# Writing the exponentials of an attention kernel to SBUF and splitting their low halves between GpSimd and VectorE

## The chip, the cores and the metric

The kernel runs on one core of a Trainium2 chip. The metric is the device time of one execution in microseconds, lower being better. Every time below is of that kind, or a stretch of one profiled execution.

## The reference

One layer of cross attention and a layer of gated experts, in float32, for 2 batches of 512 latents of width 1024 and a context of 1024 tokens each:

```
q = rms_norm((ln(x) @ Wq) by head)     32 heads of 128
k = rms_norm((kv @ Wk) by head)        8 heads, kv = context and latents, 1536 tokens
v = kv @ Wv                            8 heads
probs = softmax(q k^T / sqrt(128))     each key head serves 4 query heads
x = x + (probs @ v) @ Wo
x = x + experts(ln(x))
```

To keep float32 accuracy, every product is made from halves: an operand is split into a high part, which is its rounding to a short format, and a low part, which is what the rounding left, and three matmuls add high by high, high by low and low by high.

## The kernel before

The first stage (to about 905 us of the profiled execution) makes k, q and v and stores them. The last stage (from about 2340 us) makes the experts. The change touches the stage between them, the function `attention`.

**Units of work.** The loop `run(k)` runs for the 8 key heads, k = 0 to 7, and once more (k = 8) to empty the pipeline. One pass has 96 slots. In each slot TensorE makes one tile of scores (three matmuls at L51 to L53: 128 queries by 512 keys in `ps_s`), in five of six slots a part of 2 or 3 matmuls of the output projection (L1074, `ps_m`, one unit of 12 matmuls in 6 slots), and one step of probabilities by values (three matmuls, `ps_o`). Three score tiles are a top: 128 queries by all 1536 keys. A pass has 32 tops; four tops are a head of 512 queries, numbered n; four heads are one batch, so a batch of one key head is 16 tops or 48 slots, b = 0 first.

**A top t.** `ps_s` has two places, t % 2. VectorE takes the largest of each tile (L1168) and joins them (L1199); ScalarE makes the exponentials of the whole top in place in PSUM (L1123) with their sum, scales the sum (L1126); VectorE inverts it (L1180); ScalarE writes the high half floats `p16` in two pieces, 512 and 1024 keys (L1133, one after the other); VectorE makes the low ones in the same two pieces, `low` (L1160), from `ps_s` and `p16`. SyncE's queue then issues two transposes (L926), high and low, into `pt16`, from which the product by the values reads. TensorE's tile of scores of top t waits until the low halves of top t - 2 are written: the first tile for the first piece, the other two for both. The last top of a batch takes its tiles in the order 1, 2, 0, so its first tile waits for both pieces:

```python
pe.wait_ge(s_lo, tops(k, t - 2, 2) - (1 if c == 0 else 0))
```

**Orders written out by hand.** Each engine walks the slots in order and has work there by fixed lags. For top t, TensorE's tiles are at slots 12 + 3t to 14 + 3t; the exponential is at slot 15 + 3t, the high halves at 16 + 3t, the low ones at 16 + 3t, the transposes at 17 + 3t and 18 + 3t. In VectorE's slot 16 + 3t stand, in this order: largest of tile 0 of top t + 1, inversion for t, largest of tile 1, first low piece of t, in every second top an addition to `acc` (L1194), largest of tile 2, join, second low piece of t. Head n's product by the values runs on TensorE from slot 30 + 12n; its result is copied (`oraw`, L1118) and its high part made (L1142) by ScalarE at slot 42 + 12n.

**GpSimd** has three kinds of jobs, also in slot order: halves of the values (three instructions, L1003, L1006, L1008) at slots 18, 22, 26, 66, 70, 74; the low part of a head's result (`o_lo`, L1013) at slot 43 + 12n, so at 67 for head 2 and 79 for head 3; halves of a piece of Wo (L1023, L1026) at slots 58, 64, 70, 76, 82, 88, 94 and 4.

**The output projection** of a batch starts on TensorE in slot 81 for b = 0 and in slot 33 of the next pass for b = 1. In that slot, after the score tile, TensorE waits for the batch's four `o_lo` and only then goes on, in order, with everything else:

```python
if u == 0:
    pe.wait_ge(s_olo, heads(k, v // N_WO * GRP + GRP - 1))
```

Of the kernel before, what the change touches and what calls it, by code (L numbers as in the profile page):

```python
# [25 lines left out]
P = 128  # L26
# [12 lines left out]
CW = 512  # L39
# [619 lines left out]
class Loads:  # L659
# [8 lines left out]
    def __init__(self, nc, ctx, kq16, v16, v_raw, arena_b, k_s, v_s, q_s):  # L668
        def sem(name):
            return ctx.enter_context(nc.semaphore(name))  # L670

        cuts = [0]

        def take(arena, n):
            cuts[0] += n
            return arena[:, cuts[0] - n:cuts[0]]

        nk = 2 * (self.NC + 1) * CW
        self.k16 = kq16[:, 0:nk].rearrange("p (l c t) -> p l c t", l=2, t=CW)
        self.q16 = kq16[:, nk:nk + 4 * SQ].rearrange("p (r l q) -> p r l q", r=2, l=2)  # L680
        self.v16 = v16[:, :].rearrange("p (b l t d) -> p b l t d", b=NB, l=2, t=KT)
        self.v_raw = v_raw[:, :].rearrange("p (t d) -> p t d", t=KT)
        cuts[0] = 0
        self.o_lo = take(arena_b, NB * GRP * SQ).rearrange("p (b h q) -> p b h q", b=NB, h=GRP)
        self.o_first = take(arena_b, 2 * SQ).rearrange("p (h q) -> p h q", h=2)
        self.k_s, self.v_s, self.q_s = k_s, v_s, q_s
        self.s_k = [sem(f"l_k{c}") for c in range(self.NC)]
        self.s_v = [sem(f"l_v{m}") for m in range(self.NV)]
        self.s_q = [sem(f"l_q{r}") for r in range(2)]
        self.s_ehi = sem("a_ehi")  # L690
        self.s_elo = sem("a_elo")
# [27 lines left out]
            self.value(eng, 0, 0, m)  # L719


def attention(nc, sems, stores, banks, small, score_scale, spread, loads, wo, x, wr_t, acc, ident, p16, stage, hgw, norm, s_wr):

# [29 lines left out]
    with ExitStack() as ctx:  # L755
# [35 lines left out]
        s_ri = sem("b_ri")  # L791
        s_hi = sem("b_hi")
        s_lo = sem("b_lo")
        s_thi = [sem("b_thi0"), sem("b_thi1")]
        s_tlo = [sem("b_tlo0"), sem("b_tlo1")]
        s_vsc = sem("b_vsc")
# [116 lines left out]
        def sync(sp):  # L913
# [5 lines left out]
            def turn(k, t, half, ready, done):  # L919

                n, i = t // QT, t % QT
                sp.wait_ge(s_pv, tiles(k, (n - 2) * KT + KT - 1))
                sp.sem_inc(s_carry, 1)
                sp.wait_ge(ready, tops(k, t, 2))
                sp.sem_inc(s_carry, 1)
                sp.dma_start(pt16[:, n % 2, half * KT:(half + 1) * KT, i * P:(i + 1) * P],  # L926
                             p16[:, t % 2, half, :], transpose=True).then_inc(done[t % 2], 16)
# [55 lines left out]
        def gpsimd(pool):  # L983
            pool.sem_inc(s_wlo, 2 * GRP)
            pool.sem_inc(s_whi, 2 * GRP)
            pool.sem_inc(s_olo, HB)
            stores_done(pool)

            def run(k):
                for s in slots(k):  # L990
                    for b in range(NB):
                        m, rest = divmod(s - b * HALF - LAG_CONV, V_CHUNK)
                        if rest or m not in range(loads.NV) or not exists(k, b * HALF):
                            continue
                        chunk = slice(m * V_CHUNK, (m + 1) * V_CHUNK)
                        raw = v_raw[:, chunk, :].rearrange("p t d -> p (t d)")
                        hi, lo = (v16[:, b, h, chunk, :].rearrange("p t d -> p (t d)") for h in range(2))
                        if k == 0 and m == 0:
                            spread.ready(pool, b)
                        pool.wait_ge(loads.s_v[m], 16 * (k * NB + b + 1))  # L1000
                        if k > 0:
                            pool.wait_ge(s_pv, tiles(k, (b + 1) * HALF - BODY - 1))
                        nc.gpsimd.tensor_scalar(raw, raw, spread.vr[:, b:b + 1], 1.0, ALU.mult, ALU.mult)\  # L1003
                            .then_inc(s_vsc, 1)
                        pool.wait_ge(s_vsc, values(k, b, m))
                        nc.gpsimd.tensor_scalar(hi, raw, 1.0, 1.0, ALU.mult, ALU.mult).then_inc(s_vhi, 1)  # L1006
                        pool.wait_ge(s_vhi, values(k, b, m))
                        nc.gpsimd.tensor_tensor(lo, raw, hi, ALU.subtract).then_inc(s_vlo, 1)  # L1008
# [24 lines left out]
        def tensor(pe):  # L1033
# [4 lines left out]
            def run(k):  # L1038
                for s in slots(k):
                    y = s - LAG_S  # L1040
                    if exists(k, y):
# [5 lines left out]
                            pe.wait_ge(loads.s_q[r], k * (8 * HB) + 16 * (n // 2 + 1))  # L1047
                        if i == 0 and n % GRP == 0:
                            pe.wait_ge(loads.s_k[c], k * (16 * NB) + 16 * (n // GRP + 1))
                        pe.wait_ge(s_lo, tops(k, t - 2, 2) - (1 if c == 0 else 0))  # L1050
                        if isinstance(k, int) and k == 0 and t < 2:
                            pe.wait_ge(loads.s_ehi, banks[t * NCH + c])
                            pe.wait_ge(loads.s_elo, banks[t * NCH + c])
# [45 lines left out]
        def scalar(act):  # L1099
# [9 lines left out]
            def run(k):  # L1109
                for s in slots(k):  # L1110
# [8 lines left out]
                    t = at(k, s, LAG_EXP, NCH)  # L1119
                    if t is not None:  # L1120
                        act.wait_ge(s_nm, tops(k, t))
                        whole = ps_s[:, t % 2, :, :].rearrange("p c q -> p (c q)")
                        nc.scalar.activation(whole, whole, ACT.Exp, bias=nm[:, t % 2:t % 2 + 1],  # L1123
                                             scale=exp_scale, accum_out=rs[:, t % 2, 0:1]).then_inc(s_exp, 1)
                        act.wait_ge(s_exp, tops(k, t))
                        nc.scalar.activation(rs[:, t % 2, 1:2], rs[:, t % 2, 0:1], ACT.Copy, scale=1.0 / SCALE)\  # L1126
# [2 lines left out]
                    if t is not None:  # L1129
                        act.wait_ge(s_ri, tops(k, t))  # L1130
                        act.wait_ge(s_thi[t % 2], turned(k, t - 2))
                        for part in (slice(0, 1), slice(1, NCH)):
                            nc.scalar.activation(p16[:, t % 2, 0, part.start * CW:part.stop * CW],  # L1133
                                                 ps_s[:, t % 2, part, :].rearrange("p c q -> p (c q)"), ACT.Copy,
                                                 scale=ri[:, t % 2:t % 2 + 1]).then_inc(s_hi, 1)
                    n = at(k, s, LAG_O)
                    if n is not None:
# [14 lines left out]
        def vector(dve):  # L1152
# [6 lines left out]
            def low(k, t, part):  # L1159
                nc.vector.scalar_tensor_tensor(  # L1160
                    p16[:, t % 2, 1, part.start * CW:part.stop * CW],
                    ps_s[:, t % 2, part, :].rearrange("p c q -> p (c q)"), ri[:, t % 2:t % 2 + 1],
                    p16[:, t % 2, 0, part.start * CW:part.stop * CW], ALU.mult, ALU.subtract).then_inc(s_lo, 1)

            def largest(k, t, i):
# [5 lines left out]
            def run(k):  # L1171
                for s in slots(k):
# [4 lines left out]
                        largest(k, ahead, 0)  # L1177
                    if t is not None:
                        dve.wait_ge(s_rs, tops(k, t))
                        nc.vector.reciprocal(ri[:, t % 2:t % 2 + 1], rs[:, t % 2, 1:2]).then_inc(s_ri, 1)  # L1180
                    if ahead is not None:
                        largest(k, ahead, 1)
# [17 lines left out]
                                                ALU.min, accum_out=nm[:, ahead % 2:ahead % 2 + 1]).then_inc(s_nm, 1)  # L1200
                    if t is not None:
                        dve.wait_ge(s_hi, tops(k, t, 2))
                        low(k, t, slice(1, NCH))
                    if last_units(k) and s in NORM_AT:
                        if NORM_AT[s] == 0:
                            dve.wait_ge(s_pv, tiles(k, -KT - 1))
# [296 lines left out]
def cross_attention_and_experts(nc, x, ctx_t, w_kvq, q_norm, k_norm, wo, a_t, b_r, wr_t, out):  # L1503
# [5 lines left out]
    with ExitStack() as outer:  # L1509
        ident = outer.enter_context(nc.sbuf_tensor("ident", [P, P], F32))  # L1510
        with ExitStack() as early:
# [2 lines left out]
            v_raw = early.enter_context(nc.sbuf_tensor("v_raw", [P, KT * DH], F32))  # L1514
            vx_all = early.enter_context(nc.sbuf_tensor("vx_all1", [P, P], F32))
        arena_a = outer.enter_context(nc.sbuf_tensor("arena_a", [P, DC * SC], F32R))
        arena_b = outer.enter_context(nc.sbuf_tensor("arena_b", [P, DC * SC], F32R))
        rows = outer.enter_context(nc.sbuf_tensor("rows", [P, 2 * SK], F32))
        stage = rows[:, 0:2 * D].rearrange("p (r d) -> p r d", r=2)
# [10 lines left out]
        with ExitStack() as ctx:  # L1530
# [1 line left out]
            hgw = rows[:, 2 * D:3 * D].rearrange("p (r q) -> p r q", r=2)  # L1532
            norm = TokenNorm(nc, ctx, acc, arena_a, ident)
            s_wr = ctx.enter_context(nc.semaphore("c_wr"))
            second = attention(nc, outer, stores, banks, small, score_scale, spread, loads, wo, x_rows, wr_t, acc, ident, p16,
                               stage, hgw, norm, s_wr)
            with nc.Block() as block:
                @block.sync
# [51 lines left out]
```

## Time and profile before

| what | value |
|---|---|
| median of 3 runs | 2595.99 us (2592.84 to 2597.29) |
| the profiled execution, its own time | 2594.34 us |
| its span, from first to last instruction | 2592.6 us |
| granted TensorE clock, mean | 0.993 of full speed |
| TensorE busy | 2482.5 us, 96% of the span |
| VectorE busy | 1657.4 us, 64% |
| ScalarE busy | 1335.6 us, 52% |
| GpSimd busy | 513.6 us, 20% |

A row of the trace gives the start of an instruction, its duration, the engine (PE is TensorE's matmuls, DVE VectorE, ACT ScalarE, POOL GpSimd, SPq SyncE's queue of transfers), the line of the kernel, the operation and its operands; the brackets tell how long the engine stood idle before it and what ended that. Matmuls overlap, so a busy TensorE can still be slowed.

### The profile page before, as it was taken

What the parts mean: (1) busy time and instruction counts of PE and PEld (TensorE: products, weight loads), DVE (VectorE), ACT (ScalarE), POOL (GpSimd) and SP (SyncE); (2) the same over time, 40 slices, a digit from 0 to 9 for tenths busy, and PEclk for the clock granted to TensorE, in tenths of its full rate; (3) what the DMA queues carried; (4) which work ended last, traced back from release to release, by engine and by line L of the source; (5) the groups of instructions that cost most, each with busy time, mean ns of one, the idle gap of its engine ahead of it and who ended that gap; (6) DMA issues with size and microseconds to landing.
All of it is one profiled execution on the core that took longest, in us unless ns stands there. A gap on an engine that the chain in (4) does not pass through costs nothing. (4 is left out here: it accounts for less than half of the span.)

```text
span 2592.6 us, 31646 instructions
## 1 busy us (share of the span) xinstructions
PE 2482.5 (96%) x10944; PEld 1577.8 (61%) x10944; DVE 1657.4 (64%) x3125; ACT 1335.6 (52%) x1998; POOL 513.6 (20%) x488
## 2 busy tenths in 40 slices
PE   7999999999999968999999999999999999998999
PEld 6888888888888723444444444444444444446777
DVE  6421366535551178778778887887887788774742
ACT  4321344334441167666667666766666676662210
POOL 1210022222220013203213122132032131221421
PEclk9999999999999989999999999999999999999999
DMA  7642499657882289989999899899899999982411
GB/s 219 161 118 81 98 240 219 156 129 160 194 198 62 81 196 217 186 173 184 179 187 185 173 191 186 163 197 189 167 194 183 180 180 179 190 168 64 129 53 38
DMA packets 1169312, 417.90 MB, mean 161 GB/s; under 512 B 1046784, under 2 KB 1125120, under 8 KB 1169152
## 3 DMA queue, kind: packets, MB, share of 16 engines
q1 hardware_dynamic: 1022944, 369.59, 67.9%
q10 hardware_dynamic: 146208, 46.29, 7.1%
q8 instruction: 87, 1.43, 0.2%
q14 instruction: 73, 0.60, 0.1%
HBM read 138.94 MB, written 46.14 MB: 71 GB/s over the span
## 5 line engine op out<-in xcount | busy, mean ns | idle before, releaser
L1168 DVE TENSOR_REDUCE small<-ps_s 128x1 f32<-128x512 f32 x768 | 526.5, 686 | 140.2 <-PE ps_s L53 134.9
L1123 ACT ACTIVATE ps_s<-ps_s,small 128x1536 f32<-128x1536 f32 x256 | 410.3, 1603 | 278.6 <-DVE small L1199 278.6
L1160 DVE SCALAR_TENSOR_TENSOR rows<-ps_s,small,rows 128x512 f16<-128x512 f32 (+1 forms) x512 | 519.3, 1014 | 37.9 <-ACT rows L1133 21.0
L1133 ACT ACTIVATE rows<-ps_s,small 128x512 f16<-128x512 f32 (+1 forms) x512 | 432.1, 894 | 65.2 <-DVE small L1180 56.6
L51 PE MATMUL ps_s<-kq 128*128 128x512 f16 x768 | 295.3, 385 | 75.9 <-DVE rows L1160 72.0
L51 PE MATMUL ps_o<-pt,v 128*128 128x512 f16 x768 | 298.9, 389 | 4.2 <-DMA pt<-rows 4.2
L51 PE MATMUL ps_u<-w_hi,kvx_hi 128*128 128x512 f32 x768 | 299.1, 389 | 0.0
L53 PE MATMUL ps_u<-w_hi,kvx_lo 128*128 128x512 f32 x768 | 298.8, 389 | 0.0
L52 PE MATMUL ps_u<-w_lo,kvx_hi 128*128 128x512 f32 x768 | 298.8, 389 | 0.0
L52 PE MATMUL ps_s<-kq 128*128 128x512 f16 x768 | 294.5, 383 | 0.0
L53 PE MATMUL ps_s<-kq 128*128 128x512 f16 x768 | 294.4, 383 | 0.0
L52 PE MATMUL ps_o<-pt,v 128*128 128x512 f16 x768 | 291.9, 380 | 0.0
L53 PE MATMUL ps_o<-pt,v 128*128 128x512 f16 x768 | 291.8, 380 | 0.0
L1074 PE MATMUL ps_m<-wo_hi,arena_b 128*128 128x512 f32 x624 | 273.1, 470 | 2.2 <-DVE acc L1194 2.0
L286 POOL TENSOR_TENSOR rows<-kn,rows 128x512 f16<-128x512 f32 x112 | 134.3, 1199 | 642.3 <-ACT rows L391 642.3
L51 PE MATMUL ps_u<-w_hi,arena_a 128*128 128x512 f32 x512 | 204.1, 399 | 14.5 <-DVE arena_b L424 14.5
L385 ACT ACTIVATE kn<-ps_u 128x512 f32<-128x512 f32 x112 | 66.8, 596 | 289.5 <-PE ps_u L53 288.3
L444 DVE TENSOR_REDUCE ss<-kn 128x4 f32<-128x512 f32 x112 | 76.7, 685 | 216.7 <-ACT kn L385 216.6
L52 PE MATMUL ps_u<-w_lo,arena_a 128*128 128x512 f32 x512 | 203.4, 397 | 0.0
L53 PE MATMUL ps_u<-w_hi,arena_b 128*128 128x512 f32 x512 | 203.4, 397 | 0.0
L51 PEld LDWEIGHTS ps_s<-kq 128*128 128x128 f16 x768 | 75.2, 98 | 204.7 <-DVE rows L1160 115.2
L51 PEld LDWEIGHTS ps_o<-pt,v 128*128 128x128 f16 x768 | 74.5, 97 | 190.5 <-issue 155.2
(153 smaller groups left out, 3764.2 us busy)
## 6 DMA issues: line engine op xcount, KB each, us to landing
stage_a<-in_w_kvq SPq DMA_DIRECT2D x48, 1024.0 KB, 5.7
q_s<-t ACTq DMA_DIRECT2D x128, 128.0 KB, 4.3
kq<-q_s SPq DMA_DIRECT2D x64, 256.0 KB, 3.3
w_raw<-in_wo SPq DMA_DIRECT2D x64, 256.0 KB, 3.6
k_s<-t ACTq DMA_DIRECT2D x96, 128.0 KB, 2.2
v_s<-e_v ACTq DMA_DIRECT2D x48, 256.0 KB, 2.3
kq<-k_s SPq DMA_DIRECT2D x48, 256.0 KB, 3.6
v_raw<-v_s SPq DMA_DIRECT2D x48, 256.0 KB, 3.5
```

The source lines that it names most:

```text
L51: nc.tensor.matmul(out, w_hi, x_hi, start=start, stop=False)
L52: nc.tensor.matmul(out, w_hi, x_lo, start=False, stop=False)
L53: return nc.tensor.matmul(out, w_lo, x_hi, start=False, stop=stop)
L286: nc.gpsimd.tensor_tensor(n16[:, n % 2, 1, :], kn[:, n % 2, :], n16[:, n % 2, 0, :], ALU.subtract)\
L385: nc.scalar.activation(kn[:, n % 2, :], ps_u[:, s % RU, :], ACT.Square).then_inc(s_sq, 1)
L444: nc.vector.tensor_reduce(ss[:, n % 2, 0, :], kn[:, n % 2, :].rearrange("p (h d) -> p h d", h=HPC), AX.X, ALU.add).then_inc(s_ssum, 1)
L1074: last = nc.tensor.matmul(wo_bank(k, b, u), o_half[:, qs], w_half[:, h, ws], start=z == 0, stop=z == NP - 1)
L1123: nc.scalar.activation(whole, whole, ACT.Exp, bias=nm[:, t % 2:t % 2 + 1], scale=exp_scale, accum_out=rs[:, t % 2, 0:1]).then_inc(s_exp, 1)
L1133: nc.scalar.activation(p16[:, t % 2, 0, part.start * CW:part.stop * CW], ps_s[:, t % 2, part, :].rearrange("p c q -> p (c q)"), ACT.Copy, ...
L1160: nc.vector.scalar_tensor_tensor(p16[:, t % 2, 1, part.start * CW:part.stop * CW], ps_s[:, t % 2, part, :].rearrange("p c q -> p (c q)"), ...
L1168: nc.vector.reduce_max(mx[:, t % 2, i:i + 1], ps_s[:, t % 2, chunks(t // QT, t % QT)[i], :], AX.X)\
```

## The change

The exponentials of a top go to a new buffer `e32` in SBUF (two places of 1536 floats, in space at the start of `arena_b`), and ScalarE's high halves and VectorE's low ones read it there. TensorE's tiles of top t wait only for the exponential of top t - 2. VectorE makes the low halves of the first 1024 keys in two pieces of 512; those of the last 512 keys are made by GpSimd, at slot 16 + 3t ahead of its other jobs, in two instructions: a product in place in `e32`, then the subtraction of the high half. The exponential of top t waits for all readers of `e32` of top t - 2, the low transpose also for GpSimd's piece. Cut to its core:

```diff
-        cuts[0] = 0
+        cuts[0] = 2 * SK
@@ SyncE's queue, turn()
                 sp.wait_ge(ready, tops(k, t, 2))
+                if half:
+                    sp.wait_ge(s_plo, tops(k, t))
@@ GpSimd, at the head of each slot
+                    t = at(k, s, LAG_LO, NCH)
+                    if t is not None:
+                        last = e32[:, t % 2, NCH - 1, :]
+                        cols = slice((NCH - 1) * CW, NCH * CW)
+                        pool.wait_ge(s_hi, tops(k, t, 2))
+                        nc.gpsimd.tensor_scalar(last, last, ri[:, t % 2:t % 2 + 1], 1.0, ALU.mult, ALU.mult)\
+                            .then_inc(s_pn, 1)
+                        pool.wait_ge(s_pn, tops(k, t))
+                        pool.wait_ge(s_tlo[t % 2], turned(k, t - 2))
+                        nc.gpsimd.tensor_tensor(p16[:, t % 2, 1, cols], last, p16[:, t % 2, 0, cols], ALU.subtract)\
+                            .then_inc(s_plo, 1)
@@ TensorE
-                        pe.wait_ge(s_lo, tops(k, t - 2, 2) - (1 if c == 0 else 0))
+                        pe.wait_ge(s_exp, tops(k, t - 2))
@@ ScalarE
-                        whole = ps_s[:, t % 2, :, :].rearrange("p c q -> p (c q)")
-                        nc.scalar.activation(whole, whole, ACT.Exp, bias=nm[:, t % 2:t % 2 + 1],
+                        act.wait_ge(s_lo, tops(k, t - 2, 2))
+                        act.wait_ge(s_plo, tops(k, t - 2))
+                        act.wait_ge(s_hi, tops(k, t - 2, 2))
+                        nc.scalar.activation(e32[:, t % 2, :, :].rearrange("p c q -> p (c q)"),
+                                             ps_s[:, t % 2, :, :].rearrange("p c q -> p (c q)"), ACT.Exp, bias=nm[:, t % 2:t % 2 + 1],
...
-                                                 ps_s[:, t % 2, part, :].rearrange("p c q -> p (c q)"), ACT.Copy,
+                                                 e32[:, t % 2, part, :].rearrange("p c q -> p (c q)"), ACT.Copy,
@@ VectorE, low() reads e32 as well
+                        dve.wait_ge(s_pn, tops(k, t - 2))
                         nc.vector.reciprocal(ri[:, t % 2:t % 2 + 1], rs[:, t % 2, 1:2]).then_inc(s_ri, 1)
...
-                        low(k, t, slice(1, NCH))
+                        low(k, t, slice(1, NCH - 1))
```

## Rows read from the trace of the kernel before

**Rows 1.** Busy time by engine, 1200 to 2340 us: us, PE, PEld, DVE, ACT, POOL, PEclk, DMA share, GB/s.

```profile
1200.00:2340.00 1140.00, 1096.56 (x4887) 546.68 (x4886) 912.94 (x1727) 785.32 (x1118) 251.98 (x263) 1.00 0.93 182
```

**Rows 2.** TensorE's waits, 1040 to 2340 us: total, times, longest.

```profile
PE ps_s L51 <- DVE rows L1160: 47.1, 58, 2.3
```

**Rows 3.** Order of time, TensorE, one of the short waits.

```profile
1565.56 0.39 PE L51 MATMUL ps_s<-kq 128*128 128x512 f16 x1 [0.31 <-DVE rows L1160]
1565.78 0.38 PE L52 MATMUL ps_s<-kq 128*128 128x512 f16 x1
```

**Rows 4.** Order of time: exponentials of tops 16, 17 and 21, k = 3.

```profile
1531.28 1.60 ACT L1123 ACTIVATE ps_s<-ps_s,small 128x1536 f32<-128x1536 f32 x1 [1.53 <-DVE small L1199]
1533.46 1.69 ACT L1133 ACTIVATE rows<-ps_s,small 128x512 f16<-128x512 f32 x2 [0.23 <-DVE small L1180]
1537.23 1.60 ACT L1123 ACTIVATE ps_s<-ps_s,small 128x1536 f32<-128x1536 f32 x1
1559.02 1.60 ACT L1123 ACTIVATE ps_s<-ps_s,small 128x1536 f32<-128x1536 f32 x1
```

**Rows 5.** Order of time: top 21 and the start of the output projection, slots 77 to 81.

```profile
1558.43 0.69 ACT L1118 ACTIVATE oraw<-ps_o,vo 128x512 f32<-128x512 f32 x1 [1.51 <-PE ps_o L53]
1559.35 0.39 PE L51 MATMUL ps_o<-pt,v 128*128 128x512 f16 x1
1560.88 0.61 ACT L1142 ACTIVATE o_rest<-oraw 128x512 fp32r<-128x512 f32 x1
1561.40 1.67 ACT L1133 ACTIVATE rows<-ps_s,small 128x512 f16<-128x512 f32 x2
1561.57 1.27 POOL L1013 TENSOR_TENSOR arena_b<-oraw,o_rest 128x512 fp32r<-128x512 f32 x1 [4.12 <-ACT o_rest L1142]
1562.10 0.75 DVE L1160 SCALAR_TENSOR_TENSOR rows<-ps_s,small,rows 128x512 f16<-128x512 f32 x1 [0.34 <-ACT rows L1133]
1563.59 0.77 PE L1074 MATMUL ps_m<-wo_hi,arena_b 128*128 128x512 f32 x2
1564.22 1.28 DVE L1160 SCALAR_TENSOR_TENSOR rows<-ps_s,small,rows 128x1024 f16<-128x1024 f32 x1
```

**Rows 6.** Groups by line and form: count, busy us, mean ns, idle before.

```profile
L1160 DVE SCALAR_TENSOR_TENSOR rows<-ps_s,small,rows 128x512 f16<-128x512 f32 x256 | 191.6, 748 | 37.9 <-ACT rows L1133 21.0 <-DMA pt<-rows 9.2
L1026 POOL TENSOR_TENSOR wo_lo<-w_raw,wo_hi 128x512 fp32r<-128x512 f32 x64 | 81.8, 1278 | 5.3
L1008 POOL TENSOR_TENSOR v<-v_raw,v 128x512 f16<-128x512 f32 x48 | 55.6, 1159 | 4.0
L1023 POOL TENSOR_SCALAR wo_hi<-w_raw 128x512 fp32r<-128x512 f32 x64 | 39.7, 620 | 329.9 <-DMA w_raw<-in_wo 329.9
L1003 POOL TENSOR_SCALAR v_raw<-v_raw,vr 128x512 f32<-128x512 f32 x48 | 33.4, 695 | 137.5 <-DMA v_s<-e_v 130.2 <-DMA v_raw<-v_s 7.4
L1006 POOL TENSOR_SCALAR v<-v_raw 128x512 f16<-128x512 f32 x48 | 29.7, 619 | 4.0
...
L1322 POOL TENSOR_SCALAR a_hi<-rows 128x1024 fp32r<-128x1024 f32 x16 | 17.2, 1076 | 119.2 <-PE ps_h L53 81.7 <-DMA rows<-in_a_t 37.5
```

**Rows 7.** Order of time in the experts' stage: VectorE and GpSimd together.

```profile
2419.65 1.46 DVE L1490 TENSOR_TENSOR arena_b<-rows,arena_b 128x512 fp32r<-128x512 f32 x1 [0.70 <-ACT arena_b L1415]
2420.53 1.49 POOL L1322 TENSOR_SCALAR a_hi<-rows 128x1024 fp32r<-128x1024 f32 x1
2439.04 2.40 POOL L1324 TENSOR_TENSOR a_lo<-rows,a_hi 128x1024 fp32r<-128x1024 f32 x1
2439.17 2.82 DVE L1490 TENSOR_TENSOR arena_b<-rows,arena_b 128x512 fp32r<-128x512 f32 x1 [0.70 <-ACT arena_b L1415]
2540.34 0.69 DVE L1490 TENSOR_TENSOR arena_b<-rows,arena_b 128x512 fp32r<-128x512 f32 x1 [0.70 <-ACT arena_b L1415]
```

**Rows 8.** The transposed tile, 1520 to 1565 us: us from issue to landing.

```profile
DMA to landing us min/median/max: 3.6/4.0/6.4
```

**Rows 9.** Busy time in the 6 us behind the long wait at 1609 us, columns as Rows 1.

```profile
1609.11:1615.11 6.00, 6.00 (x20) 3.03 (x21) 2.11 (x4) 2.40 (x5) 1.15 (x1) 0.72 0.86 194
```

More of the change, by code:

```diff
@@ L719, in first, with attention @@
             self.value(eng, 0, 0, m)
-def attention(nc, sems, stores, banks, small, score_scale, spread, loads, wo, x, wr_t, acc, ident, p16, stage, hgw, norm, s_wr):
+def attention(nc, sems, stores, banks, small, score_scale, spread, e32, loads, wo, x, wr_t, acc, ident, p16, stage, hgw, norm, s_wr):
     NCH = SK // CW
@@ L793, in attention @@
         s_lo = sem("b_lo")
+        s_pn = sem("b_pn")
+        s_plo = sem("b_plo")
         s_thi = [sem("b_thi0"), sem("b_thi1")]
@@ L986, in gpsimd @@
             pool.sem_inc(s_olo, HB)
+            pool.sem_inc(s_pn, TOPS)
+            pool.sem_inc(s_plo, TOPS)
             stores_done(pool)
@@ L1161, in low @@
                     p16[:, t % 2, 1, part.start * CW:part.stop * CW],
-                    ps_s[:, t % 2, part, :].rearrange("p c q -> p (c q)"), ri[:, t % 2:t % 2 + 1],
+                    e32[:, t % 2, part, :].rearrange("p c q -> p (c q)"), ri[:, t % 2:t % 2 + 1],
                     p16[:, t % 2, 0, part.start * CW:part.stop * CW], ALU.mult, ALU.subtract).then_inc(s_lo, 1)
@@ L1516, in cross_attention_and_experts @@
         arena_a = outer.enter_context(nc.sbuf_tensor("arena_a", [P, DC * SC], F32R))
+        with ExitStack() as early:
+            e32 = early.enter_context(nc.sbuf_tensor("e32", [P, 2, SK // CW, CW], F32))
         arena_b = outer.enter_context(nc.sbuf_tensor("arena_b", [P, DC * SC], F32R))
@@ L1534, in cross_attention_and_experts @@
             s_wr = ctx.enter_context(nc.semaphore("c_wr"))
-            second = attention(nc, outer, stores, banks, small, score_scale, spread, loads, wo, x_rows, wr_t, acc, ident, p16,
+            second = attention(nc, outer, stores, banks, small, score_scale, spread, e32, loads, wo, x_rows, wr_t, acc, ident, p16,
                                stage, hgw, norm, s_wr)
```

## The prediction, on record before the changed kernel ran

> **What bounds the kernel now.** I read the busy shares by stretch first, then TensorE's waits, then one pass in order of time. From 1200 to 2340 us TensorE is busy 1096.6 of 1140 us, VectorE 912.9, ScalarE 785.3 and GpSimd only 252.0 [rows 1]. So TensorE sets the time of this stage, and what the change can win is what TensorE waits for. From 1040 to 2340 us that is one thing: 58 waits, 47.1 us, of a score tile for VectorE's low halves [rows 2]. In order of time they are 15 waits of about 2.3 us, the longest, where the last top of a batch starts with tile 1, and 43 of 0.3 us, one every fourth top elsewhere (15 x 2.3 + 43 x 0.3 = 47). A wait costs a little more than its idle time: a matmul counts as busy for 0.38 us, yet the next starts 0.22 us behind it [rows 3]. With 0.165 us more for each of the 58, the waits cost 47.1 + 9.6 = **56.7 us**. From top 17 to top 21 the exponentials are 21.79 us apart with one short wait of 0.31 + 0.165 us among them [rows 3, 4], so TensorE's own work is (21.79 - 0.47) / 4 = 5.33 us per top.
>
> **What the change removes.** A score tile now needs only the exponential of two tops before. That ends 1.6 us behind its start; the low pieces of top 21 start 3.1 and 5.2 us behind it, and the second takes 1.28 us [rows 4, 5]. The old wait ended 6.5 us after the exponential's start, the new one at 1.6 us, some 5 us earlier against waits of at most 2.3 us, so all 58 go: -56.7 us. VectorE's second piece shrinks from 1.28 to 0.75 us [rows 5, 6]. I give that nothing: it lies under the next exponential, and TensorE no longer waits for it.
>
> **ScalarE** reads and writes SBUF in place of PSUM. Nearest rows: 0.61 us for 512 columns out of SBUF without a scale per row, 0.69 us out of PSUM with one [rows 5]. I take nothing, with 0.1 us per top as the other end; it would lie under ScalarE's own waits (1.53 us before top 16 [rows 4]).
>
> **What it adds to GpSimd, and who is behind it.** Per top a product (0.70 us, the form of L1003) and a subtraction into half floats (1.16 us, L1008) [rows 6], 0.08 us between them for the semaphore: 1.94 us. In all 256 x 1.94 = 497 us on an engine that was idle 78% of the stage [rows 1]. By the mean it fits: 5.33 us per top hold 1.94 plus the old 252.0 / 1140 x 5.33 = 1.18. But GpSimd works in order, and its new piece must wait until both high pieces of its top are written, 4.07 us after the exponential's start (1561.40 + 1.67 against 1559.02 [rows 4, 5]). Before, `o_lo` of a batch's last head ran as soon as its high part stood, at 1561.57 to 1562.84, and TensorE wanted it at 1563.7 [rows 5]. Now the low piece of top 21 stands ahead of it in the same slot 79 (for b = 1, top 5 in slot 31), and TensorE stands in slot 81 with everything else behind.
>
> For **b = 1**: high pieces end at 1563.07, + 0.05 + 1.94, + 1.27 for `o_lo`, + 0.05: 1566.4, so TensorE waits 2.7 us. To that comes the next point.
>
> **VectorE and GpSimd together.** VectorE's low halves so far read one tile from PSUM. From now on they read two from SBUF. The one place of the trace where VectorE does such an instruction beside GpSimd is the experts' stage. Alone, L1490 takes 0.69 us; started 0.13 us behind an instruction of GpSimd of 2.40 us it takes 2.82 us, that is the 2.27 us that GpSimd had left and 0.55 more [rows 7]. The other way round a product of GpSimd whose mean is 1.08 us took 1.49 us when VectorE had been waiting ahead of it [rows 6, 7]. They go one after the other, and the one that waits gets the next turn. The Trainium skill (GPSIMD Engine Reference, Key points) says that GpSimd shares its SBUF interfaces with VectorE and contends with VectorE instructions that have two SBUF inputs. The trace agrees, with its 2.82 us. So each low piece of VectorE that meets GpSimd holds it 0.55 us. At b = 1 the second piece of top 21's counterpart (due 5.2 us after the exponential) waits under GpSimd's subtraction and goes ahead of `o_lo`: 2.7 + 0.55 = **3.2 us** of wait.
>
> For **b = 0** GpSimd comes to slot 79 with a queue. From the end of the high pieces of top 16 (1533.46 + 1.69 = 1535.15 [rows 4]) it must do, in order: low 16, Wo (slot 64), values (66), low 17, `o_lo` of head 2 (67), low 18, values and Wo (70), low 19, values (74), low 20, Wo (76), low 21, `o_lo` of head 3 (79). With rows 6: 6 low pieces x 1.94 = 11.6; 3 of Wo x (0.62 + 1.28 + 0.08) = 5.9; 3 of values x (0.70 + 0.62 + 1.16 + 0.16) = 7.9; 2 of `o_lo` x 1.27 = 2.5. Sum 28.0 us. In between VectorE has 11 low pieces (the second of top 16 to the second of top 21), x 0.55 = 6.1. Together 34.1, with 0.4 for starts that miss each other 34.5, so until 1569.6. TensorE wants it at 1563.7, less the short wait of 0.47 that has gone: 1563.2. **6.4 us** of wait. A part of it falls earlier: the low transposes of top 19 go about 3.5 us later, and need 4.0 us to land [rows 8], so the product by the values of slot 78 (1559.35 [rows 5]) waits some 2 us; that is within the 6.4, since it moves TensorE's arrival at slot 81.
>
> There are 8 starts of the kind b = 0 and 7 of b = 1 that still have low pieces ahead of them: 8 x 6.4 + 7 x 3.2 = **73.6 us**.
>
> **The clock.** Behind 4 of the 15 long waits (1071, 1162, 1609, 2056 us) the granted clock over the next 6 us is 0.72 to 0.73 and 1.00 behind the others; a stretch of those runs at the 1.2 GHz level, and 0.28 x 6 = 1.7 us are lost each time [rows 9]. The new waits are longer and, with slot 78, 23. I take 3 more such stretches: +5 us; ends 0 and 19 x 1.7 = 32.
>
> **The fill** (905 to 1040 us) is set by the chain of the exponentials and stays: 0, with 3 us either way as its ends (some 25 tops by 0.1 us).
>
> **Sum**, against the profiled execution's 2594.3 us: -56.7 + 73.6 + 5 = +22, 2616. The median of the runs is 1.7 us above that execution, so **2618 us**.
>
> **Rivals.**
>
> *GpSimd keeps up* (faster). Were there no turns between the two engines, b = 0 has 28.0 us of jobs from 1535.15, ready at 1563.2, and then the low piece of top 21 and `o_lo` alone set it, 2.7 us as for b = 1: 15 x 2.7 = 41, so 2594.3 - 56.7 + 41 + 1.7 = 2580. For it: the operand from `e32` might be read otherwise than L1490's. Against it: the rows show the turns plainly, with two SBUF operands on each side [rows 7]. It decides from where the queue's waits at b = 0 stay under 4.3 us ((56.7 - 22.4) / 8). Chance 0.16.
>
> *It comes out even.* The queue is worked off partly in gaps that I do not see and the b = 0 wait is about 4 us, no more slow stretches: 2594.3 - 56.7 + 32 + 22.4 + 1.7 = 2594. Chance 0.10.
>
> *VectorE's low pieces themselves get slower.* Each piece of 512 takes as long as 1024 do now, 1.28 us in place of 0.75 [rows 5, 6]. Then GpSimd is held 0.53 us longer 11 times per b = 0 and once per b = 1: 8 x 5.8 + 7 x 0.5 = 50 more, 2668. For it: no instruction of this form with two SBUF tensors is in the trace. Against it: L1490, a plain subtraction with two of them, takes 0.69 us for 512 [rows 7], one pass. The Trainium skill (Vector Engine (DVE) Microarchitecture Reference, Points that are easy to get wrong) says that this family of instruction with two SBUF sources other than bf16 halves its throughput, which is this rival. Chance 0.08.
>
> *The new wait is hidden anyway* is not among them: TensorE waits in its own order at slot 81, and only an engine change could avoid it.
>
> **Chances and range.** My case 0.66, its own range 2600 to 2636 (b = 0 waits of 5 to 8 us, 0 to 8 more slow stretches). With the rivals the range for 8 in 10 is 2580 to 2645. A measurement of this kernel can tell 0.2%, 5 us. Faster by more: the first rival and the edge of the second, 0.18; within: 0.10; slower: 0.72.
>
> **What would show it.** In the changed profile: no waits of `ps_s` for L1160; TensorE's matmuls of `ps_m` waiting on GpSimd's L1013 15 times, in pairs of about 3 and 4 to 6 us; 8 waits of `ps_o` for the transposed tile; low pieces of VectorE between 0.75 and 2 us long, by whether GpSimd runs, and GpSimd's subtraction above 1.16 us; GpSimd busy near 1000 us. I am wrong if the low pieces keep 0.75 us throughout, if `ps_m` waits under 2 us, or if the exponentials fall behind TensorE in every top, which would make the chain of the softmax the bound.

## The result and the profile after

The changed kernel takes 2645.5 us (median of 4 runs, 2635.6 to 2647.8) against 2595.1 for the kernel before: a ratio of 1.0184, with a 95% interval of 1.0168 to 1.0201. The forecast was 2618. The direction was right and the size was not: the loss is 50 us, not 22, and the time is half a microsecond outside the range.

The profiled execution took 2647.8 us. Its line numbers have moved: L1142 is the exponential, L1153 the high halves, L1180 VectorE's low ones, L1002 and L1006 GpSimd's product and subtraction, L1030 `o_lo`, L1091 the output projection, L930 the transposes. Busy time in 1200 to 2340 us of the kernel after, columns as [rows 1]:

```profile
1200.00:2340.00 1140.00, 1076.43 (x4720) 533.60 (x4718) 888.11 (x1673) 773.64 (x1081) 690.39 (x661) 0.98 0.90 176
```

GpSimd rose from 252 to 690 us, and TensorE does fewer matmuls in the same time (4720 against 4887). What it waits for, kernel after, 1040 to 2340 us (total, times, longest), which answers to [rows 2]:

```profile
PE ps_m L1091 <- POOL arena_b L1030: 36.6, 14, 3.0
PE ps_s L51 <- DMA kq<-k_s: 19.3, 14, 2.6
PE ps_o L51 <- DMA pt<-rows: 10.8, 8, 2.2
PE ps_m L1091 <- DVE acc L1215: 2.1, 7, 0.4
```

The wait for VectorE's low halves, 47.1 us before, is gone. Four others stand there; of these the kernel before had in the same stretch one of 2.0 us for an addition, after its last exponential, and one of 0.5 us for a transposed tile. In order of time, kernel after, the start at b = 1:

```profile
1496.56 1.75 ACT L1153 ACTIVATE rows<-e,small 128x512 f16<-128x512 f32 x2
1498.41 0.69 POOL L1002 TENSOR_SCALAR e<-e,small 128x512 f32<-128x512 f32 x1 [2.96 <-ACT rows L1153]
1499.18 1.15 POOL L1006 TENSOR_TENSOR rows<-e,rows 128x512 f16<-128x512 f32 x1
1499.43 1.46 DVE L1180 SCALAR_TENSOR_TENSOR rows<-e,small,rows 128x512 f16<-128x512 f32 x1
1500.30 1.71 POOL L1030 TENSOR_TENSOR arena_b<-oraw,o_rest 128x512 fp32r<-128x512 f32 x1
1502.06 0.50 PE L1091 MATMUL ps_m<-wo_hi,o_rest 128*128 128x512 f32 x1 [3.00 <-POOL arena_b L1030]
```

It is the forecast chain: high pieces, GpSimd's pair, then `o_lo` with VectorE's piece let in ahead of it, and TensorE standing for 3.00 us, seven times. At b = 0 it waits for a transposed tile and then for `o_lo`:

```profile
1402.07 0.38 PE L51 MATMUL ps_o<-pt,v 128*128 128x512 f16 x1 [1.42 <-DMA pt<-rows]
1407.23 1.71 POOL L1030 TENSOR_TENSOR arena_b<-oraw,o_rest 128x512 fp32r<-128x512 f32 x1
1409.00 0.74 PE L1091 MATMUL ps_m<-wo_hi,arena_b 128*128 128x512 f32 x2 [2.41 <-POOL arena_b L1030]
```

The wait that the forecast had not is the one for keys, at slots 61 and 109. Kernel after, order of time:

```profile
1267.71 1.46 DVE L1180 SCALAR_TENSOR_TENSOR rows<-e,small,rows 128x512 f16<-128x512 f32 x1
1271.68 0.44 SPq L697 DMA_DIRECT2D kq<-k_s  x1
1276.15 0.39 PE L51 MATMUL ps_s<-kq 128*128 128x512 f16 x1 [1.88 <-DMA kq<-k_s]
```

SyncE's queue issues, in order, the low transpose of the last top but two of the batch, a load of values, and then the load of the next keys for tile 1. The first waits for the low halves. Before, TensorE stood at slot 57 for those same low halves, so queue and TensorE left that point together. Now TensorE walks past it, and the load comes late for it.

The groups of the kernel after (columns as [rows 6]) show the two engines holding each other:

```profile
L1180 DVE SCALAR_TENSOR_TENSOR rows<-e,small,rows 128x512 f16<-128x512 f32 x512 | 520.9, 1017 | 51.6 <-ACT rows L1153 38.5 <-DMA pt<-rows 12.5
L1006 POOL TENSOR_TENSOR rows<-e,rows 128x512 f16<-128x512 f32 x256 | 319.1, 1247 | 21.4
L1002 POOL TENSOR_SCALAR e<-e,small 128x512 f32<-128x512 f32 x256 | 197.4, 771 | 689.6 <-ACT rows L1153 689.5
L1030 POOL TENSOR_TENSOR arena_b<-oraw,o_rest 128x512 fp32r<-128x512 f32 x48 | 78.3, 1632 | 20.2 <-ACT o_rest L1162 20.2
```

VectorE's piece of 512 has a mean of 1017 ns against 748 [rows 6]: of the 512 pieces 219 ran free in about 0.75 us, and 293 began under an instruction of GpSimd and lasted what that had left plus 0.54 us. GpSimd's forms of 0.70, 1.16 and 1.27 us have means of 0.77, 1.25 and 1.63.

The clock behind two waits of the kernel after, 2.41 and 3.00 us long:

```profile
1409.00:1415.00 6.00, 6.00 (x27) 3.23 (x28) 3.77 (x7) 2.37 (x3) 3.82 (x4) 1.00 0.70 132
1502.06:1508.06 6.00, 6.00 (x20) 3.09 (x20) 1.39 (x3) 1.44 (x2) 1.85 (x2) 0.72 0.69 131
```

After 3.00 us of standing, a part of the next 6 us runs at the 1.2 GHz level, and 20 matmuls are done where 27 were. It is so behind 6 of the 7 waits of b = 1, behind 4 of the 7 of b = 0, and behind 3 of the 14 for keys (2.0 to 2.6 us long). Summed as (1 - granted clock) x time, from the first matmul of the output projection to the last exponential, the kernel after loses 22.2 us and the kernel before 6.8 us.

Between the two kernels the 53.4 us of the profiled executions fall into three stretches: to the first matmul of the output projection ("the fill") 1026.2 before and 1040.1 after, +13.9; from there to the last exponential ("the steady part") 1305.0 and 1341.7, +36.7; behind it +2.9, where the kernel after loses 3.4 us of clock and the kernel before nothing. The sum over the steady part comes out near: -56.7, plus the four waits 68.8, plus 43 x 0.165 = 7.1 for their surroundings, plus 15.4 of clock = +34.6.

In the fill the clock differs too. Kernel before and kernel after, 905 to 1040 us, columns as [rows 1]:

```profile
905.00:1040.00 135.00, 102.62 (x425) 41.50 (x426) 105.69 (x209) 95.73 (x137) 30.72 (x34) 0.92 0.97 205
905.00:1040.00 135.00, 93.67 (x363) 37.51 (x363) 90.93 (x188) 87.20 (x122) 77.92 (x74) 0.82 0.87 189
```

From 905 us to the end of the fill (1 - clock) x time is 10.2 us before and 23.9 after. That is as large as the whole growth of the fill. In the steady part the slow stretches followed long waits; whether here they are a cause apart from the waits is not shown.

### The profile page after: what moved, and what is told of

Its sections match the earlier page's. It is cut to its first block and busy times, and to the rows that moved or that the text cites. A ratio compares the mean times of both kernels' runs of the same rounds, so it can differ in the third digit from the quotient of the medians.

```text
span 2646.0 us, 33184 instructions
## 1 busy us (share of the span) xinstructions
PE 2505.5 (95%) x10944; PEld 1588.6 (60%) x10944; DVE 1655.8 (63%) x3125; ACT 1353.6 (51%) x1998; POOL 1081.7 (41%) x1000
## 5 line engine op out<-in xcount | busy, mean ns | idle before, releaser
L1142 ACT ACTIVATE e<-ps_s,small 128x1536 f32<-128x1536 f32 x256 | 417.5, 1631 | 338.6 <-DVE small L1220 335.8
L1180 DVE SCALAR_TENSOR_TENSOR rows<-e,small,rows 128x512 f16<-128x512 f32 x512 | 520.9, 1017 | 51.6 <-ACT rows L1153 38.5
L1153 ACT ACTIVATE rows<-e,small 128x512 f16<-128x512 f32 (+1 forms) x512 | 449.9, 926 | 57.5 <-DVE small L1201 45.6
L1002 POOL TENSOR_SCALAR e<-e,small 128x512 f32<-128x512 f32 x256 | 197.4, 771 | 689.6 <-ACT rows L1153 689.5
L51 PE MATMUL ps_s<-kq 128*128 128x512 f16 x768 | 298.2, 388 | 43.9 <-DMA kq<-k_s 22.2
L51 PE MATMUL ps_o<-pt,v 128*128 128x512 f16 x768 | 302.9, 394 | 27.5 <-DMA pt<-rows 27.5
L1006 POOL TENSOR_TENSOR rows<-e,rows 128x512 f16<-128x512 f32 x256 | 319.1, 1247 | 21.4
L53 PE MATMUL ps_o<-pt,v 128*128 128x512 f16 x768 | 297.0, 387 | 0.0
L52 PE MATMUL ps_o<-pt,v 128*128 128x512 f16 x768 | 296.3, 386 | 0.0
L1091 PE MATMUL ps_m<-wo_hi,arena_b 128*128 128x512 f32 x624 | 274.6, 473 | 17.8 <-POOL arena_b L1030 15.6
L1091 PE MATMUL ps_m<-wo_hi,o_rest 128*128 128x512 f32 x368 | 190.1, 517 | 23.1 <-POOL arena_b L1030 21.0
```

The source lines that it names most:

```text
L51: nc.tensor.matmul(out, w_hi, x_hi, start=start, stop=False)
L52: nc.tensor.matmul(out, w_hi, x_lo, start=False, stop=False)
L53: return nc.tensor.matmul(out, w_lo, x_hi, start=False, stop=stop)
L1002: nc.gpsimd.tensor_scalar(last, last, ri[:, t % 2:t % 2 + 1], 1.0, ALU.mult, ALU.mult)\
L1006: nc.gpsimd.tensor_tensor(p16[:, t % 2, 1, cols], last, p16[:, t % 2, 0, cols], ALU.subtract)\
L1091: last = nc.tensor.matmul(wo_bank(k, b, u), o_half[:, qs], w_half[:, h, ws], start=z == 0, stop=z == NP - 1)
```

## The experiments

All are compared with the kernel before on the same chip. Fill and steady part are those of the profiled execution, which can differ between runs of one kernel by a few microseconds.

| label | time, us | ratio, 95% interval | fill | steady |
|---|---|---|---|---|
| (before) | 2595 to 2597 | 1 | 1026.2 | 1305.0 |
| (after) | 2645.5 | 1.0184, 1.0168 to 1.0201 | 1040.1 | 1341.7 |
| sbuf | 2587.5 | 0.9963, 0.9949 to 0.9976 | 1030.2 | 1287.6 |
| olo_first | 2602.5 | 1.0022, 1.0012 to 1.0031 | 1039.2 | 1295.9 |
| dve_k0 | 2638.0 | 1.0157, 1.0142 to 1.0173 | 1033.2 | 1338.6 |
| psum_low | 2713.5 | 1.0444, 1.0426 to 1.0461 | 1043.0 | 1408.0 |
| after_key | 2632.2 | 1.0137, 1.0123 to 1.0151 | 1041.3 | 1326.9 |
| sbuf_key | 2581.5 | 0.9942, 0.9930 to 0.9955 | 1032.9 | 1281.2 |
| olo_key | 2596.9 | 1.0000, 0.9991 to 1.0009 | 1040.0 | 1290.8 |
| half | 2605.4 | 1.0031, 1.0017 to 1.0045 | 1035.3 | 1307.4 |
| before_key | 2602.9 | 1.0021, 1.0012 to 1.0030 | 1029.7 | 1304.2 |
| sbuf_key2 | 2574.5 | 0.9914, 0.9900 to 0.9927 | 1034.4 | 1273.1 |
| sbuf_key_add | 2549.1 | 0.9816, 0.9803 to 0.9829 | 1033.2 | 1247.4 |
| split_best | 2568.2 | 0.9888, 0.9875 to 0.9902 | 1039.1 | 1264.6 |

### sbuf: the exponentials in SBUF alone

```diff
-                        nc.gpsimd.tensor_scalar(last, last, ri[:, t % 2:t % 2 + 1], 1.0, ALU.mult, ALU.mult)\
-                        nc.gpsimd.tensor_tensor(p16[:, t % 2, 1, cols], last, p16[:, t % 2, 0, cols], ALU.subtract)\
...
-                        low(k, t, slice(1, NCH - 1))
+                        low(k, t, slice(1, NCH))
```

> The exponentials go to SBUF, and VectorE makes all low halves as before, in pieces of 512 and 1024 keys; GpSimd has nothing new. Theory: the loss of the change lies in GpSimd's part, and the SBUF part by itself wins. The 58 waits of a score tile for the low halves go (56.7 us with their surroundings), no wait of ps_m for GpSimd comes, the fill stays at its old length. What stays of the change's costs is the key load: the product of the old 2.3 us wait at slots 57 and 105 was the time in which the keys of tile 1 were loaded, so 15 waits of about 1.6 us come in its place (24 us), with about 5 us of half speed clock. 2594 - 57 + 24 + 5 = 2566 us. Rival 1, the key loads are late only because GpSimd is late: no such waits, 2540 us. Rival 2, reading and writing the exponentials in SBUF is itself dear (ScalarE's chain, VectorE with two SBUF operands): 2600 us or more.

2587.5 us: the SBUF part wins and GpSimd's part loses, but the win is 8 us and not 30. Waits of TensorE, 1030 to 2400 us of this run:

```profile
PE ps_s L51 <- DMA kq<-k_s: 14.6, 14, 1.8
PE ps_m L1074 <- DVE acc L1196: 9.1, 30, 2.0
```

The keys come late without GpSimd's part too, so rival 1 falls. The second line was on no list: VectorE's addition frees the one bank `ps_m`, stands behind a low piece in its slot, and that piece now waits for GpSimd's old jobs as well (mean 962 ns for 512 keys in the steady part; 1154 ns for the 130 that began under an instruction of GpSimd, 756 for the others). These waits cost more than the 9.1 us shown, as the last pair of runs tells. The fill took 4 us more, where nothing was forecast; 3.5 us more of it were lost to the clock (13.7 against 10.2).

### olo_first: the order on GpSimd

```diff
                 for s in slots(k):
+                    n = at(k, s, LAG_OLO)
+                    if n is not None:
+                        pool.wait_ge(s_ohi, heads(k, n))
...
                     t = at(k, s, LAG_LO, NCH)
```

> As the changed kernel, but in each slot GpSimd makes the low part of a head's result ahead of the low halves. Theory: the order costs the 3.00 us of each b = 1 start, which vanish (7 x 3 = 21 us), and of the b = 0 starts the 2.4 us for the low part vanish too, while the wait of slot 78 for the transposed tile stays (11 us or a little more, as the low halves come 1.3 us later at slot 67). Some half speed clock goes with them (8 us). 2645 - 21 - 17 - 8 + 4 = 2603 us. Rival, the load of GpSimd as a whole sets the end and the order only moves the waits from ps_m to the transposed tile: 2635 to 2645 us, with waits of ps_o for the tile grown by 20 us or more.

2602.5 us, 43 less for an exchange of two jobs. The 36.6 us of waits for `o_lo` are 1.0 us (4 waits), no part of the steady part is below full clock, and the transposed tile costs 10.3 us as before the exchange, not 20 more. GpSimd does as much as in the changed kernel:

```profile
1200.00:2340.00 1140.00, 1103.55 (x4900) 545.90 (x4899) 917.97 (x1739) 805.04 (x1127) 707.16 (x683) 1.00 0.93 183
```

So the place of the work, not its amount, cost most. The steady part fell by 45.8 us: 35.6 of waits with 2 for their surroundings, 22.2 of clock and 7 of keys (12.1 in place of 19.3) make 67; against them stand the waits for `acc`, 12.6 us in 28 where 4.1 us in 8 were, and these cost more than they show. The fill moved by 1 us only. That the time met the forecast 2603 is in part luck: the clock and the keys gave back more than was forecast, the additions took it.

### dve_k0: GpSimd out of the first pass

```diff
+                    if t is not None and k == 0:
+                        pool.wait_ge(s_hi, tops(k, t, 2))
+                        pool.sem_inc(s_pn, 1)
+                        pool.sem_inc(s_plo, 1)
-                        low(k, t, slice(1, NCH - 1))
+                        low(k, t, slice(1, NCH if k == 0 else NCH - 1))
```

> As the changed kernel, but in the pass k = 0 VectorE makes all low halves (second piece of 1024 keys) and GpSimd none. Theory: the fill became 13.9 us longer because GpSimd took 4.6 us per top of a pass whose exponentials come at a faster pace, and was behind; without it the first unit of the output projection starts near 1026 us as before, and the waits of the starts within k = 0 go too (3.8 us for b = 0, about 3 for b = 1 which is in slot 33 of k = 1 and may stay). 2645 - 14 - 4 = 2627 us. Rival, the fill is longer because of the exponentials in SBUF (ScalarE or the new waits of the exponential on the readers of e32): first unit of the output projection still near 1040 us, 2641 us.

2638.0 us, nearer the rival's 2641 than the 2627 of the theory. The ratio fell from 1.0184 to 1.0157, and the fill from 1040.1 to 1033.2: half of the 13.9 us, not all. So about 7 us belong to GpSimd's work. The four runs in which VectorE makes all low halves have fills of 1030.2 to 1034.4 us, 4 to 8 above the kernel before, so the other half comes with the exponentials in SBUF; whether the waits for the high halves, which GpSimd here still keeps in its order, take a part is not shown. TensorE's waits for the transposed tile in the fill, 905 to 1040 us, kernel after:

```profile
PE ps_o L51 <- DMA pt<-rows: 16.8, 5, 7.3
```

and this run:

```profile
PE ps_o L51 <- DMA pt<-rows: 13.8, 5, 4.9
```

Before they were 3.7 us. TensorE, no longer held by the low halves, meets the transposes instead; the longest, 7.3 us at slot 78, is 4.9 us without GpSimd's work.

### psum_low: VectorE without two SBUF operands

```diff
+                        nc.scalar.activation(whole, whole, ACT.Exp, ...)
+                        nc.scalar.activation(e32[:, t % 2, NCH - 1, :], ps_s[:, t % 2, NCH - 1, :], ACT.Exp, ...)
+                        if c < NCH - 1:
+                            pe.wait_ge(s_lo, tops(k, t - 2, 2) - 1 + c)
```

> The exponentials of the first 1024 keys stay in PSUM, in place, and VectorE makes their low halves from there, in two pieces of 512; those of the last 512 keys go to SBUF, where GpSimd makes the low halves as in the changed kernel. ScalarE's exponential is in two instructions for this, and the sum is put together from two. Tiles 0 and 1 of TensorE wait for VectorE's pieces again, tile 2 for the exponential only. So GpSimd has the same work, and VectorE no instruction with two SBUF operands. Theory: the two engines no longer hold each other; VectorE's pieces last 0.75 us throughout, GpSimd's keep 0.70 and 1.16 us, its busy time falls from 1082 to about 1000 us, and the pair of waits at b = 0 (3.8 us) shrinks to about 1 us; b = 1 to 2.5 us. The waits of score tiles at slots 57 and 105 return with about 2 us each (30 us with their surroundings) and cover the key loads. 2594 - 27 + 8 + 18 + 5 = 2598, with up to 10 more for the fill. Rival, GpSimd's queue is full without any holding: b = 0 keeps 3.8 us, busy time of GpSimd 1080, time 2630 us or more.

Its groups:

```profile
L1187 DVE SCALAR_TENSOR_TENSOR rows<-ps_s,small,rows 128x512 f16<-128x512 f32 x512 | 383.2, 749 | 145.9 <-ACT rows L1160 138.6 <-DMA pt<-rows 7.3
L1007 POOL TENSOR_TENSOR rows<-e,rows 128x512 f16<-128x512 f32 x256 | 297.0, 1160 | 21.3
L1003 POOL TENSOR_SCALAR e<-e,small 128x512 f32<-128x512 f32 x256 | 177.9, 695 | 856.3 <-ACT rows L1160 856.3
```

With one operand in PSUM the two engines leave each other alone: 749, 1160 and 695 ns on average, the free durations, and GpSimd is busy 982.6 us, not 1081.7, against the rival's 1080. Of VectorE's first pieces, 49 began under an instruction of GpSimd and took 746 ns, as the others did. The wait at b = 1 fell from 3.00 to 2.18 us, and b = 0 to at most 2.17. As a forecast of time it failed by 115 us. ScalarE has three more instructions per top, two of them readings of the sum, and its first high piece has 1024 keys here (1109 ns) where it had 512, so VectorE's first low piece starts later as well. That this longer chain is what costs the time was not tested by itself, but TensorE waits for the low halves again:

```profile
PE ps_s L51 <- DVE rows L1187: 65.5, 76, 2.7
```

So the run shows what holding costs each instruction, and nothing about the whole.

### after_key, sbuf_key, olo_key: the key load ahead of the transpose

```diff
-                    if s == start + LAG_S - 1:
-                        for c in range(1, NCH):
+                    for c, slot in ((1, start + LAG_S - 4), (2, start + LAG_S - 1)):
+                        if s == slot:
```

> As the changed kernel, but SyncE issues the load of the keys of tile 1 three slots earlier in its own order, ahead of the low transpose of the batch's last top but two and of a load of values, not behind them; it still waits for the last use of the old keys. Theory: the 14 waits of a score tile for these keys (19.3 us, 21.6 with their surroundings) exist because TensorE no longer waits for the low halves that SyncE's queue waits for; ahead of that transpose the load lands in time and they go. 2645 - 20 = 2625 us, with the waits of ps_m for GpSimd as before (36.6 us). Rival, the load only pushes the transposes back, and the waits turn up as waits of ps_o for the transposed tile: 2640 us or more.

> The exponentials in SBUF with all low halves by VectorE, and the earlier issue of the key load of tile 1. Theory: the 15 waits for the keys go (17.0 us, 19.5 with their surroundings) and nothing comes in their place: 2587 - 19 = 2568 us, which would be 1% faster than the kernel before. Rival, VectorE and the transposes are the next limit close behind, and the waits for the accumulation (9.1 us) and the transposed tile (12.2 us) grow as TensorE gets there sooner: 2580 us or more.

> The changed kernel with both orders mended: on GpSimd the low part of a head's result ahead of the low halves, on SyncE the earlier load of the keys of tile 1. Theory: the two losses are separate and add up: 2602.5 less 14 waits for keys (15.9 us, 18 with their surroundings) = 2585 us, so the split itself would be even with or a little faster than the kernel before, but still behind the kernel with exponentials in SBUF and VectorE alone. Rival, GpSimd's load as such, by the late transposed tiles (25.1 us), takes it all back: 2598 us or more.

All three gained, 13, 6 and 6 us where 20, 19 and 18 were expected; sbuf_key and olo_key ended near the times of their rivals, 2581.5 against 2580 and 2596.9 against 2598. Waits of the changed kernel with this edit, from 1041 us on:

```profile
PE ps_m L1091 <- POOL arena_b L1030: 35.2, 14, 3.0
PE ps_s L51 <- DMA kq<-k_s: 9.5, 11, 1.7
```

The cause stands: an earlier place in SyncE's queue takes half of the waits. The rest are tile 2's, whose load is issued some 5.3 us ahead of its use and was hidden behind tile 1's wait. The `o_lo` waits and the clock (20.5 us lost in the steady part, 22.2 before the edit) are nearly untouched, so these losses are separate.

### half: GpSimd makes 256 keys

```diff
-                        last = e32[:, t % 2, NCH - 1, :]
+                        last = e32[:, t % 2, NCH - 1, CW // 2:CW]
```

> As the changed kernel, but GpSimd makes the low halves of the last 256 keys only and VectorE's second piece has 768. GpSimd's two instructions should take about 0.38 and 0.61 us in place of 0.70 and 1.16, so some 1.07 us per top, not 1.94. Theory: the wait at b = 1 is the two instructions that stand ahead of the low part of the head's result, so it falls by the 0.87 us from 3.00 to about 2.1 us, and the pair at b = 0 (3.8 us) goes to 1 us or less, as GpSimd's queue is worked off by slot 79. 2645 - 7 x 0.9 - 8 x 3 - 8 for the clock - 4 in the fill = 2603 us. Rival, what costs is that VectorE and GpSimd hold each other, which VectorE's longer second piece makes worse: 2630 us or more, b = 1 unchanged at 3 us.

2605.4 us against 2603 forecast, but by partly other numbers, so the agreement is in part luck. b = 0 fell to 0.75 us, but b = 1 only to 2.56:

```profile
1482.36 0.67 POOL L1006 TENSOR_TENSOR rows<-e,rows 128x256 f16<-128x256 f32 x1
1482.83 1.02 DVE L1181 SCALAR_TENSOR_TENSOR rows<-e,small,rows 128x768 f16<-128x768 f32 x1
1482.99 1.98 POOL L1030 TENSOR_TENSOR arena_b<-oraw,o_rest 128x512 fp32r<-128x512 f32 x1
1485.02 0.50 PE L1091 MATMUL ps_m<-wo_hi,o_rest 128*128 128x512 f32 x1 [2.56 <-POOL arena_b L1030]
```

`o_lo` lasts 1.98 us, 0.71 over its 1.27, since it waits for VectorE's piece, now of 768 keys. The clock lost in the steady part is 10.2 us in place of 22.2, with shorter waits.

### before_key, sbuf_key2, sbuf_key_add, split_best

before_key and sbuf_key2 issue the keys of tile 2 early too. sbuf_key_add and split_best also move VectorE's addition:

```diff
+                    if wo_part(k, s):
...
+                            nc.vector.tensor_tensor(part, part, wo_bank(k, b, u), ALU.add).then_inc(s_add, 1)
                     if t is not None:
                         dve.wait_ge(s_hi, tops(k, t, 2) - 1)
                         dve.wait_ge(s_tlo[t % 2], turned(k, t - 2))
                         low(k, t, slice(0, 1))
```

> The kernel before with the loads of the keys of tiles 1 and 2 issued earlier by SyncE (three and two slots), nothing else. Theory: before the change these loads are covered by the 2.3 us in which TensorE waits at slots 57 and 105 for the low halves, so there is nothing to win: 2596 us, within 0.2% of the kernel before, with no wait of a score tile for keys in either. Rival, the order of SyncE's queue matters in itself: a difference of more than 5 us either way.

> Exponentials in SBUF, all low halves by VectorE, and now the keys of tile 1 and of tile 2 issued earlier (three and two slots). In the run with tile 1 alone the 6 waits that were left in the steady part belong to tile 2, whose load was issued 5.3 us ahead of its use. Theory: they go too (6.5 us, 7.5 with their surroundings): 2581.5 - 7.5 = 2574 us. Rival, the transposes issued behind them come late instead: 2581 us or more.

> As the run with both key loads earlier, and VectorE makes the addition to acc ahead of its first low piece and not behind it. The low piece with its two SBUF operands waits for GpSimd, and so the addition, and behind it TensorE's next unit in the one bank ps_m (32 waits, 9.8 us, 15 with their surroundings). Theory: these waits go, 2574 - 12 = 2562 us. Rival, the low pieces come 0.7 us later in every second top, and with them the transposes: waits of ps_o for the transposed tile take their place, 2574 us or more.

> The changed kernel with GpSimd's piece kept and three orders mended: the low part of a head's result first on GpSimd, both key loads earlier on SyncE, the addition to acc ahead of VectorE's first low piece. Theory: against the run with the first two mended (2597 us) the keys of tile 2 (6.0 us) and the additions (12.1 us in 24 waits, 16 with their surroundings) go: 2575 us, still behind the version in which VectorE makes all low halves, by the 7 to 9 us by which the fill is longer. Rival, the load of GpSimd makes the transposed tiles late and they take it all back: 2595 us.

before_key wins nothing, as was expected of loads that the old wait covered: its steady part is that of the kernel before (1304.2 against 1305.0). It is 0.2% slower, at the edge of what was called equal, with 3.5 us in the fill. sbuf_key2 met its 2574, and has no wait for keys left in the steady part.

sbuf_key_add gained 25 us where 12 were expected, and is the fastest of all: 1.8% under the kernel before. The waits for `acc`, 9.4 us in 32 (one of them, 2.0 us, behind the steady part), had cost far more than their idle time. sbuf_key2, order of time:

```profile
1427.91 0.38 PE L53 MATMUL ps_s<-kq 128*128 128x512 f16 x1
1428.52 0.71 PE L1074 MATMUL ps_m<-wo_hi,arena_b 128*128 128x512 f32 x2 [0.23 <-DVE acc L1196]
```

and sbuf_key_add:

```profile
1408.48 0.38 PE L53 MATMUL ps_s<-kq 128*128 128x512 f16 x1
1408.51 0.82 PE L1074 MATMUL ps_m<-wo_hi,arena_b 128*128 128x512 f32 x2
```

The first matmul of a unit starts 0.61 us behind the score tile's last in place of 0.03: 0.58 us for a wait shown as 0.23. Over all 582 such starts in sbuf_key2 the distance adds up to 48.7 us, over the 581 in sbuf_key_add to 16.5; 56 of them, with 0.05 us of idle time or more, make 32.1 of the 48.7. The 32 us less are enough for the whole gain of 25.

split_best, with GpSimd's piece and all orders mended, beats the kernel before by 1.1% but stays 19 us behind sbuf_key_add, with 18.4 us of waits for the transposed tile against 5.2, and 6 us more fill. So even with these orders mended, GpSimd's piece costs more than it gives VectorE back.

## Why the prediction was wrong in size

- **The removed waits, -56.7: right** as far as they go; none is left. What failed first is the step beside it, which gave nothing to what they had covered. It asked what is late next on TensorE and GpSimd, not on SyncE. The key loads cost 19.3 + 14 x 0.165 = 21.6 us (after_key halves these waits, sbuf_key2 has none left, before_key wins nothing); the additions 2.1 us more.
- **The new waits, +73.6: right in mechanism, too large.** b = 1 is 3.00 us each, 3.2 forecast. b = 0 is a pair of 1.4 and 2.4 us in most passes, 4.2 with surroundings, 6.4 forecast. The queue from the high halves of top 16 to the end of `o_lo` took 32.3 us in the pass of 1409 us, 34.5 forecast: eleven of GpSimd's instructions in it were held, by 0.19 to 0.44 us and 4.2 in all, where the forecast took 11 x 0.55 = 6.1. TensorE, without its wait for the tile, came to slot 81 28.4 us behind the same point, 28.05 forecast. In all 36.6 + 10.8 + 22 x 0.165 = 51.0.
- **The direction** was right in part by luck. With the waits as they came, the forecast's own sum of waits is -56.7 + 51.0 = -5.7 us, a gain; only the clock, the keys and the fill make the loss.
- **The clock, +5: too small.** 15.4 in the steady part. Only 4 of 15 waits of 2.3 us had a slow stretch behind them [rows 9], but 13 of the 28 waits for `o_lo` and keys had, 6 of the 7 of 3.00 us among them. I had taken 3 more than before; 9 more are there.
- **The fill, 0: wrong,** +13.9. It said that the chain of exponentials sets the fill, and costed that chain alone. GpSimd's 1.94 us per top, where many exponentials are 4.6 us apart, and the transposes behind it were not worked out there, nor was the clock. About half of the growth goes when GpSimd makes nothing in the first pass (dve_k0).
- **GpSimd and VectorE take turns: right**, and shown by psum_low in both directions: 1017 to 749 ns and 1247 to 1160 ns. The Trainium skill (GPSIMD Engine Reference, Key points) lays this contention on VectorE instructions with two SBUF inputs; the run with one in PSUM agrees, with its 749 ns. GpSimd was busy 1082 us, about 1000 forecast.
- **Rivals.** That the low pieces take twice as long is out: a free piece with both tensors in SBUF took 0.75 us, as from PSUM. The Trainium skill (Vector Engine (DVE) Microarchitecture Reference, Points that are easy to get wrong) has such sources at half throughput; here, with float32 and float16, the measurement decides, and it shows no difference. That GpSimd keeps up is out by the turns, which its mechanism excludes, though its own sign, a wait at b = 0 under 4.3 us, came true with 4.2. That it comes out even had this wait right at about 4 us, and failed by the clock, the keys and the fill.

Too much for the waits (-22.6), too little for keys (21.6), additions (3.3 with surroundings), clock (10.4), fill (13.9), the end (2.9): +29.5 against the 31.4 by which 53.4 exceeds the forecast 22. What stays open is why the exponentials in SBUF alone lengthen the fill by some 4 to 8 us. In sbuf 3.5 us more of the fill are lost to the clock, and TensorE's waits for the transposed tile are 10.8 us in place of 3.7, but no run took these apart.

## What to carry to other kernels

A wait removed from the bounding engine was also the cover of everything issued behind the same event: list each queue that passes that event and when its next transfer is wanted. Work added to an in-order engine costs by where it stands, so put the job with a waiting consumer first; exchanging two jobs was worth 43 us here. And a small wait ahead of a matmul is priced by the distance between starts, not by the idle time shown.

## What the runs showed of the hardware

- A wait shown as 0.23 us ahead of a float32 unit of the output projection moved its start by 0.58 us; ahead of a half-float score tile 0.31 us moved it by 0.47.
- Exponentials from PSUM to SBUF took 1631 ns for 1536 columns, in place in PSUM 1603; high halves of 1024 keys out of SBUF 1133 ns, out of PSUM 1106.
- A VectorE piece that meets GpSimd lasts until GpSimd's instruction ends and 0.54 us more, and the next of GpSimd's instructions then waits for it: `o_lo` took 1.71 us where it takes 1.27 alone.
